# Last feed-forward: ScalarE's rounding of a row set between two halves of a later row's gelu

### What does this kernel compute?

```python
def _L3_ffn_ref(x, w1, w2):          # 512 -> 2048 -> 512
    def _bitlinear(x, w):
        rms = jax.lax.rsqrt(jnp.maximum(jnp.mean(w * w), EPS))
        w_quant = jnp.clip(jnp.round(w * rms), -1.0, 1.0) / rms
        scale = 127.0 / jnp.maximum(jnp.max(jnp.abs(x), axis=-1, keepdims=True), EPS)
        x_quant = jnp.clip(jnp.round(x * scale), -128.0, 127.0) / scale
        return jnp.einsum('bsd,fd->bsf', x_quant, w_quant)
    h = _bitlinear(x, w1)
    h = jax.nn.gelu(h, approximate=False)
    out = _bitlinear(h, w2)
    return out
x = x + _L3_ffn_ref(_layernorm(x, axis=-1), L3_ffn_w1, L3_ffn_w2)
```

### What was edited?

ScalarE's `gelu` takes a list of chunks. The rounding of tile t + 1 is put between chunks 0, 1 and chunks 2, 3 of the gelu of tile t + 2. The order becomes rounding 0, gelu 2 (chunks 0, 1), rounding 1, gelu 2 (chunks 2, 3), gelu 3 (chunks 0, 1), rounding 2, gelu 3 (chunks 2, 3), rounding 3.

```diff
-                def gelu(t):
-                    for ch in range(4):
+                def gelu(t, chs=range(4)):
+                    for ch in chs:
                         act.wait_ge(sem("up3_ready"), 4 * t + ch + 1)
...
                 gelu(0)
                 tokens_turned(st, x3T, (2, 3))
                 gelu(1)
-                for t in range(TT):
-                    integers(t)
+                integers(0)
+                for t in range(TT - 1):
                     if t + 2 < TT:
-                        gelu(t + 2)
+                        gelu(t + 2, range(2))
+                    integers(t + 1)
+                    if t + 2 < TT:
+                        gelu(t + 2, range(2, 4))
```

### What did one profiled run look like?

The page is one execution under the profiler, slowest core; times in us unless marked ns, Lnnn a source line. Parts: engine busy times, 40 slices in busy tenths (PEclk is TensorE's granted clock), DMA queues, the critical chain, the costliest instruction groups (busy, mean ns, idle before and its releaser), DMA issues.

```text
span 2473.4 us, 36664 instructions
## 1 busy us (share of the span) xinstructions
PE 2367.2 (96%) x13799; PEld 1985.4 (80%) x13799; DVE 1530.7 (62%) x2538; ACT 1165.6 (47%) x2182; POOL 1080.5 (44%) x857
## 2 busy tenths in 40 slices
PE   9999999999998999999999999899889999999997
PEld 7899977887786769998788877788668999878884
DVE  6677745654225767775487765524754777457776
ACT  3566732443332346665344356434344666533433
POOL 2455522543444765553255306957211555324440
PEclk9999999999999999999999999999999999999999
DMA  8422221221333222213643253222133221423320
GB/s 284 157 92 93 77 86 38 66 63 39 90 97 135 94 79 69 72 66 137 205 136 107 88 168 113 71 89 89 38 150 108 70 83 53 155 86 105 97 84 18
DMA packets 87985, 244.09 MB, mean 99 GB/s; under 512 B 8867, under 2 KB 26275, under 8 KB 79504
## 3 DMA queue, kind: packets, MB, share of 16 engines
q1 hardware_dynamic: 75520, 186.82, 22.5%
q0 software_dynamic: 12304, 55.08, 6.6%
HBM read 211.43 MB, written 22.05 MB: 94 GB/s over the span
## 4 chain that ended last, share of the span: by engine, by line
PE 56%; DVE 23%; issue 9%; ACT 7%; POOL 5%; DMA 1%; ACTq 0%; SPq 0%; POOLq 0%; DVEq 0%
PE banks L805 12%; DVE arena L2437 9%; PE bank L805 8%; PE bank L1026 5%; PE banks L1484 5%; DVE arena_r L2544 5%; PE bank L1207 5%; ACT arena_r L1689 3%; PE bank L1509 3%; POOL arena L3226 2%; PE banks L1178 2%; ACT arena L1707 2%; PE banks L1022 2%; PE bank L1441 2%; PE banks L1193 2%
## 5 line engine op out<-in xcount | busy, mean ns | idle before, releaser
L3062 POOL TENSOR_TENSOR arena<-arena 128x1024 f32<-128x1024 f32 x192 | 364.2, 1897 | 420.8 <-DVE arena L2441 420.8
L805 PE MATMUL bank<-arena_r 128*128 128x256 f32 (+1 forms) x2747 | 444.5, 308 | 2.9 <-ACT arena_r L1689 2.6
L805 PEld LDWEIGHTS bank<-arena_r 128*128 128x128 f32 x2747 | 368.6, 189 | 23.5 <-issue 4.0
L1689 ACT ACTIVATE arena_r<-bank 128x512 fp32r<-128x512 f32 x448 | 264.0, 594 | 223.8 <-PE bank L988 169.6
L2544 DVE TENSOR_TENSOR arena_r<-bank,arena_r 128x512 fp32r<-128x512 f32 x384 | 263.4, 686 | 38.5 <-ACT arena_r L1689 37.8
L805 PE MATMUL banks<-arena_r,kv_r 128*128 128x512 f32 x768 | 256.1, 414 | 1.3 <-DVE arena L2497 1.3
L1707 ACT ACTIVATE arena<-banks,arena 128x1024 f32<-128x1024 f32 x192 | 214.4, 1117 | 76.9 <-DVE arena L2437 75.7
L1689 ACT ACTIVATE arena<-banks 128x512 f32<-128x512 f32 (+2 forms) x242 | 144.5, 601 | 215.5 <-PE banks L805 72.4
L2437 DVE TENSOR_REDUCE arena<-banks 128x1 f32<-128x1024 f32 x192 | 234.6, 1222 | 2.7 <-PE banks L805 1.0
L988 PE MATMUL bank<-const,arena 128*128 128x128 f32 x1536 | 229.6, 272 | 5.1 <-DVE kvT_r L2432 2.4
L805 PE MATMUL banks<-arena_r 128*128 128x512 f32 (+1 forms) x901 | 225.0, 393 | 7.9 <-DVE arena_r L2520 2.6
(11 more groups left out here) (337 smaller groups left out, 4513.8 us busy)
## 6 DMA issues: line engine op xcount, KB each, us to landing
arena_r<-kvx SPq DMA_DIRECT2D x32, 1024.0 KB, 5.0
kvx<-arena_r SPq DMA_DIRECT2D x8, 2048.0 KB, 6.3
wo<-in_o_a SPq DMA_DIRECT2D x64, 256.0 KB, 2.6
wq_pair<-in_o_x SPq DMA_DIRECT2D x48, 320.0 KB, 4.2
wq<-in_q_a SPq DMA_DIRECT2D x48, 256.0 KB, 2.7
wq_pair<-in_q_x SPq DMA_DIRECT2D x16, 704.0 KB, 4.0
wq_pair<-in_q_x SPq DMA_DIRECT2D x8, 1216.0 KB, 6.4
arena<-in_q_x SPq DMA_DIRECT2D x8, 1216.0 KB, 5.2
```

Source lines behind the costliest of these rows:

```text
L805: m = pe.matmul(out, w, a, start=start and n == 0, stop=stop and n == len(parts) - 1)
L1689: act.activation(out, in_, ACT.Copy).then_inc(sem(name), 1)
L3062: pool.tensor_tensor(probs[n % 4], probs[n % 4], xinv[n % 4].broadcast_to([P, LK]), ALU.mult).then_inc(sem("normed_x"), 1)
```

### How long did it take before?

| what | value |
|---|---|
| time, median of 3 runs (lowest to highest) | 2475.92 us (2474.38 to 2476.49) |
| the profiled execution: own time / span | 2475.22 us / 2473.4 us |
| TensorE busy / ScalarE busy / VectorE busy, whole span | 96% / 47% / 62% |
| mean granted TensorE clock, whole span | 0.988 |
| the feed-forward's work after its first rounding starts | 2435.80 to 2470.94 us of the span |

### What happened to the run time?

The kernel needs nearly the same time, 0.14% less.

| what | before | after |
|---|---|---|
| time, median of 20 runs (lowest to highest) | 2475.09 us (2471.03 to 2477.43) | 2471.57 us (2467.58 to 2474.98) |
| ratio after to before, 95% interval | | 0.9986 [0.998, 0.9993] |
| the profiled execution: own time / span | 2475.22 / 2473.4 us | 2467.78 / 2466.0 us |
| first rounding starts | 2435.80 us | 2432.47 us |
| from there to the end of the last addition | 35.14 us | 31.04 us |

The account below looks back on a forecast made before the run. The prediction took ScalarE's rounding to stand on the last stage's chain that ended last; savings of 2.25 us (TensorE's stop) and 1.3 us (tile 2's copies) sum to 3.55 us, giving 2472.4 us, between 2470.6 and 2474.6.

Parts of the forecast that it names:

- The rounding fits into ScalarE's idle time under the down-projection: Last stage, ScalarE: tile 1's 2.19 us rounding fits the 3.63 us idle before chunk 2 of tile 2's gelu.
- TensorE's stop ahead of tile 1's transposes goes, 2.25 us: Last stage, TensorE: waits for tile 1's rounding vanish, 1.86 us before the transposes' first half and 0.39 us between halves.
- VectorE's copies land before TensorE needs them: Last stage, VectorE: copies follow its maxima directly, so tile 3's `up` and gelu come about 2.25 us earlier.
- The second copy of tile 2 comes 1.3 us earlier behind the maxima: Last stage, VectorE: 2.69 us from tile 3's maxima to tile 2's second copy shrinks to 1.4, so 1.3 us goes.
- Tile 2's rounding may cost a few tenths, since it ends just before chunk 2 of tile 3 is ready: Last stage, ScalarE: tile 2's rounding ends shortly before tile 3's chunk 2 is ready, possibly costing a few tenths.
- The clock as the way to slower, held unlikely: TensorE's slow rate returns for two down-projections, 5.2 us more, ending at 2477.6 us; slower by over 0.2% had chance 0.03.

### Why was the prediction right?

The main cause: ScalarE's order no longer puts a rounding that is ready behind a gelu that is not. (Tiles 0 to 3 are the stage's four sets of 128 rows, a chunk is a quarter of a tile's hidden values, and a tile's down-projection is TensorE's multiplication by the second weight.) From the start of down-projection 0 to the end, the last stage took 29.06 us before and 25.15 us after, at a granted clock of 1.00 in both, and 25.15 us again in a second profile. The 3.91 us are what the change is worth; the medians, 3.5 us apart with an interval of 1.7 to 5.0 us, hold it.

The prediction was 2472.4 us against 2471.57 measured, by a sum of 3.55 us. That the medians differ by 3.52 us is in part luck: their interval is over 3 us wide, and the stage itself shows 3.91. The 0.8 us between forecast and result come from the starting point, 2475.92 us as the median of three runs, where twenty runs gave 2475.09. Point by point:

- *The rounding fits into ScalarE's idle time under the down-projection.* So it did: tile 1's ran from 2439.15 to 2441.32, and chunk 2's gelu, which follows it, still waited 1.56 us for TensorE. With the rounding put one chunk later, outside that idle time, the stage gained 0.49 us in place of 3.91: tile 1's transposes again waited for it, 1.00 and 0.39 us, and tile 2's rounding held up tile 3's last gelu chunk, for which VectorE waited 1.62 us before it could copy tile 2.
- *TensorE's stop ahead of tile 1's transposes goes, 2.25 us.* The mechanism was right and the term too small: it measured 2.59 us, in the changed kernel and in a run with tile 1's rounding moved alone. The 2.25 was the sum of two idle times in the trace, 1.86 and 0.39 us. Idle time is counted from the modelled end of one matmul to the start of the next, but matmuls that follow each other overlap. With the stops, the two groups of eight transposes took 0.61 and 0.62 us; without, all sixteen took 1.06, which is 0.17 less. And they began 0.16 us before the last `up` matmul ended (2443.54 against 2441.81 + 1.89). 2.25 + 0.17 + 0.16 makes 2.58. The Trainium skill says in "TensorE: Matmul & The Clock Gate", in the steps of a matmul under Part 2, that "the 128-cycle drain of one matmul overlaps the 128-cycle fill of the next"; these two overlaps agree with it in kind. Each is longer than 128 cycles at that page's 2.4 GHz, which by estimate are 0.05 us.
- *VectorE's copies land before TensorE needs them.* The two copies of tile 1 ran from 2445.25 to 2446.54 and down-projection 1 started at 2446.16, without an idle time of its own: its first eight matmuls need only the first copy, done 0.69 us after 2445.25.
- *The second copy of tile 2 comes 1.3 us earlier behind the maxima.* Measured 1.33 us: 1.01 between down-projections 1 and 2 and 0.32 between 2 and 3. With tile 2's rounding moved alone the stage gained 1.29 us, which with the 2.59 of tile 1's alone makes 3.88 of the 3.91, so the two gains are separate and add up.
- *Tile 2's rounding may cost a few tenths, since it ends just before chunk 2 of tile 3 is ready.* It cost nothing that shows: that gelu started 1.07 us after its `up` matmuls (2449.61 to 2450.68), as tile 2's did (2441.81 to 2442.88). But it had no room left: the rounding, 2.19 us from 2448.53, ended as that gelu began.
- *The clock as the way to slower, held unlikely.* In both profiles of the changed kernel the clock was 1.00 from down-projection 0 on. It did fall once, in one of two runs with tile 1's rounding moved alone, to 0.75 between down-projections 2 and 3, and took 1.37 us (6.90 for 5.53); in the other run it held. So such falls come with single executions; that they are no more frequent in the new order, two profiles don't show.

The profiled spans, 7.4 us apart, would have told a wrong story. 3.33 us of that arose ahead of the stage, where the code is the same. Between 400 and 640 us, in which stretch the gap opened, the clock was 0.98 before and 1.00 after. The start of the last stage moved between 2432.47 and 2441.42 us over all the profiles taken.

### What carries over to other kernels?

An engine with a low busy share, here ScalarE at 47% of the span, can still hold the chain by its order: look in the stage at hand for an engine that waits for a late input while a later instruction of its own was already ready, and put that instruction into the wait, ahead of the piece that comes late and not behind it. Price a stop of TensorE by the start-to-start times on both sides; the idle time in the trace leaves out the overlap that the stop destroys, here 0.33 us on 2.25. And when a change is worth a tenth of a per cent, measure it between two events of its own stage: here such stretches came back within 0.1 us at a like clock, while whole runs spread over 7.

### What did the runs show of the hardware?

The granted clock differed between executions at the same place and after the same idle time. Ahead of the first transposes of the last stage TensorE was idle for 1.91 us in every profile. In six of eight the clock from the first rounding to down-projection 0 then was 0.71 to 0.73, and the stretch took 5.9 to 6.1 us; in the other two (the kernel with the roundings behind three chunks, and the second run with tile 1's rounding moved alone) it stayed at 1.00, and the stretch took 4.42. In the kernel before, eight matmuls of `up` took 3.19 us within the stretch of the low clock, and eight others took 1.89 us at the full one. The Trainium skill, "TensorE: Matmul & The Clock Gate", Part 1, has two levels for this clock, 1.2 GHz after idling and 2.4 GHz when the engine is kept busy. The factor of two agrees: the weight loads of the slow matmuls started 0.43 us apart (2439.28, 2439.71, 2440.14), and the sixteen matmuls of down-projection 0, in 3.45 us of the chain at a clock of 1.00, come to 0.22 us each. That idling brings the low level is shown only in part, since the same 1.91 us were followed by it in six profiles and not in two.
